# The tail of an eight-core Perceiver block: sums copied to SBUF, normed rows turned as bf16 halves, fp32 queries and keys, another order in attention and in the council stage

### Which function is being tuned?

```python
# x: (16, 64, 512); every step below works on a layer norm of x without weights
# a0: self attention, 16 heads of 32, causal, with biases
q, k, v = y @ wq + bq, y @ wk + bk, y @ wv + bv
x = x + softmax(q k^T / sqrt(32) + causal) v @ wo + bo
# mix: token shift feed forward
y_prev = concatenate([zeros, y[:, :-1]])
xr, xk = mu_r * y + (1 - mu_r) * y_prev, mu_k * y + (1 - mu_k) * y_prev
x = x + sigmoid(xr @ W_r.T) * (square(relu(xk @ W_k.T)) @ W_v.T)
# win: the council; win_states are 3 rows of the context for each token
sj = einsum((y @ Wqj.T), win_states @ Wkj.T) / sqrt(512)   # its first logit is replaced by a rule of the three
si = einsum((y @ Wqi.T), win_states @ Wki.T) / sqrt(512)
cv = w[0] * softmax(sj) @ (win_states @ Wvj.T) + w[1] * softmax(si) @ (win_states @ Wvi.T)
x = x + cv @ Wout.T * gain
# a1: self attention as a0, without the causal mask
# mlp: ternary weights
x = x + layernorm(gelu(y @ sign_fc.T)) @ sign_proj.T
```

### What does the change do?

- Sums: after the moments' first step ScalarE copies the sum from PSUM to `X`, and VectorE writes `ybuf` from `X` in two halves.
- Turning: the high 16 bits of `ybuf` are turned as bf16, half by half; the low half is made ahead of turning (`y_low`), turned as bf16 and copied by VectorE. Products with `yT` begin with the first half of the channels.
- Attention: q and k are kept in fp32 with their bias added by VectorE, the scores are one fp32 product in place of three bf16 ones, and the v product stands behind the scores. The product `four` (for the mlp's norm) stands ahead of a1, no longer inside it.
- Mix: the turned `y` is written one column aside of itself (`moved`); VectorE forms differences and both mixtures; the products `shift` and `step` are gone from TensorE and their matrices from GpSimd.
- Council: the chain of set j and that of set i follow each other, in other orders on all three engines; the first set's turned product stands ahead of the second set's rows.
- ScalarE: `abs_sum(1, 0)` to `abs_sum(1, 2)` stand ahead of a0's exponentials and `abs_sum(1, 3)` ahead of the mix product's square; the signs of `proj` stand between the council's copies; single-element activations stand ahead of the exponentials, the sigmoid and the gelus.

```diff
+                begun = part == 1
                 for at, n in enumerate(order):
                     w = low_of(key) if n == 2 else high_of(key)
                     x = xT[1] if n == 1 else xT[0]
-                    (waits[0], waits[1], lambda: wait_low(pe, key))[n]()
...
+                    if at == 1 and len(waits) == 3:
+                        waits[2]()
+                    for half in range(2):
+                        if n == 0:
+                            waits[0](half)
+                        elif half == 0:
+                            (waits[1], lambda: wait_low(pe, key))[n - 1]()
+                        for m in range(KC):
+                            sl = slice(m * P, (m + 1) * P)
+                            for k in (2 * half, 2 * half + 1):
+                                ins = pe.matmul(bank[:, sl], w[:, k, sl], x[:, k, :], start=not begun,
+                                                stop=at == 2 and half == 1 and m == KC - 1 and k == KC - 1 and part != 0)
+                                begun = True
                 return ins
...
             def turn_y(name):
-                bank = take(("y", name))
...
+                for half in range(2):
+                    bank = take(("y", name, half), False).bitcast(BF16)
+                    pe.wait_ge(y_ready, y_count(name, half))
+                    for k in (2 * half, 2 * half + 1):
+                        sl = slice(k * P, (k + 1) * P)
+                        ins = pe.transpose(bank[:, sl], high_part(ybuf)[:, sl], ident_high)
+                    ins.then_inc(banks.ready(("y", name, half)), 1)
+                return (lambda half: banks.wait_freed(pe, ("y", name, half)), lambda: banks.wait_freed(pe, ("y", name, 2)),
+                        lambda: turn_y_low(name))
+            def turn_y_low(name):
+                bank = take(("y", name, 2), False).bitcast(BF16)
+                pe.wait_ge(y_low_ready, LOW_LAYERS.index(name) + 1)
+                for k in range(KC):
+                    sl = slice(k * P, (k + 1) * P)
+                    ins = pe.transpose(bank[:, sl], y_low[:, sl], ident_high)
+                ins.then_inc(banks.ready(("y", name, 2)), 1)
...
             def attention(name):
                 n = BLOCKS[name]
-                v_bank = take((name, "v"), False)
-                pe.wait_ge(rows_loaded, 16)
-                row(v_bank, 0, 2 * n + 1, True)
                 waits = turn_y(name)
                 for x in "qk":
-                    bank = take((name, x))
+                    bank = take((name, x), False)
                     wait_loaded(pe, (name, x))
                     turned_product(bank, (name, x), yT, waits).then_inc(banks.ready((name, x)), 1)
-                wait_loaded(pe, (name, "v"))
-                product(v_bank, (name, "v"), yT, waits, first=False).then_inc(banks.ready((name, "v")), 1)
+                    waits = waits[:2]
                 for r in range(4):
...
                         for b in range(NB):
                             t = slice(S * b, S * b + S)
                             keys = slice(S * (NB * (m // 2) + b), S * (NB * (m // 2) + b) + S)
-                            for i, (lq, lk) in enumerate(((0, 0), (0, 1), (1, 0))):
-                                ins = pe.matmul(bank[half, keys], qT[lq][f, m, t], kT[lk][f, m, t], start=n == 1 and i == 0,
-                                                stop=i == 2 and (n == 1 or m >= KC - 2 and b == NB - 1))
+                            ins = pe.matmul(bank[half, keys], qf[f, m, t], kf[f, m, t], start=n == 1,
+                                            stop=n == 1 or m >= KC - 2 and b == NB - 1)
                     ins.then_inc(banks.ready(key), 1)
-                if n == 1:
...
+                v_bank = take((name, "v"), False)
+                pe.wait_ge(rows_loaded, 16)
+                row(v_bank, 0, 2 * n + 1, True)
+                wait_loaded(pe, (name, "v"))
+                product(v_bank, (name, "v"), yT, waits, first=False).then_inc(banks.ready((name, "v")), 1)
                 sum_bank = take((name, "o"), False)
...
-            for i in range(2):
...
+            for half in range(2):
+                bank = take(("y", "mix", half), False)
+                pe.wait_ge(y_ready, y_count("mix", half))
+                for k in (2 * half, 2 * half + 1):
+                    ins = pe.transpose(bank[:, k * P:(k + 1) * P], ybuf[:, k * P:(k + 1) * P], ident[:])
+                ins.then_inc(banks.ready(("y", "mix", half)), 1)
...
             waits = turn_y("win")
+            bank = take(("win", "qj"))
+            wait_loaded(pe, ("win", "qj"))
+            turned_product(bank, ("win", "qj"), yT, waits).then_inc(banks.ready(("win", "qj")), 1)
+            waits = waits[:2]
+            sum_bank = take(("win", "out"), False)
+            held.add(banks.at[("win", "out")][0])
+            residual(sum_bank)
+            bank = take(("win", "kj"), False)
+            wait_loaded(pe, ("win", "kj"))
+            product(bank, ("win", "kj"), qjT, parts_of(("win", "qj"))).then_inc(banks.ready(("win", "kj")), 1)
+            bank = take(("win", "qi"))
+            wait_loaded(pe, ("win", "qi"))
+            turned_product(bank, ("win", "qi"), yT, waits).then_inc(banks.ready(("win", "qi")), 1)
+            bank = take(("win", "ki"), False)
+            wait_loaded(pe, ("win", "ki"))
+            product(bank, ("win", "ki"), qiT, parts_of(("win", "qi"))).then_inc(banks.ready(("win", "ki")), 1)
+            cv_bank = take(("win", "cv"))
+            held.add(banks.at[("win", "cv")][0])
+            for s, x in enumerate(("vj", "vi")):
+                bank = take(("comb", s))
+                pe.wait_ge(comb_ready, s + 1)
+                turned(bank, comb[:, s]).then_inc(banks.ready(("comb", s)), 1)
+                wait_loaded(pe, ("win", x))
+                ins = turned_product(cv_bank, ("win", x), combT[s], parts_of(("comb", s)), s)
+            ins.then_inc(banks.ready(("win", "cv")), 1)
+            wait_loaded(pe, ("win", "out"))
+            product(sum_bank, ("win", "out"), aT, parts_of(("win", "cv")), first=False).then_inc(banks.ready(("win", "out")), 1)
             held.clear()
...
-            def keep_x(bank, layer):
-                act.wait_ge(y_ready, LAYERS.index(layer) + 1)
+            def keep_x(bank, nth):
+                act.wait_ge(mean_ready, nth)
                 copy(X[:], bank).then_inc(x_copied, 1)
+            def high_y(name):
+                for half in range(2):
+                    key = "y", name, half
+                    banks.wait_ready(act, key)
+                    copy(yT[0][:, 2 * half:2 * half + 2, :],
+                         bank_of(key).bitcast(BF16)[:, 2 * half * P:(2 * half + 2) * P].rearrange("p (k n) -> p k n", k=2))\
+                        .then_inc(banks.freed(key), 1)
             def attention(name):
                 n = BLOCKS[name]
-                keep_x(bank_of(("win", "out")) if n else psum[:, 7], name)
...
+                keep_x(bank_of(("win", "out")) if n else psum[:, 7], (1, 3)[n])
+                high_y(name)
+                if n == 0:
+                    for i in range(3):
+                        abs_sum(1, i)
+                else:
                     banks.wait_ready(act, "four")
                     copy(four_rows[0:4], bank_of("four")[0:4]).then_inc(banks.high("four"), 1)
                     banks.wait_high(act, "four")
                     act.sem_inc(banks.freed("four"), 1)
+                act.activation(warm[0:1], ident[0:1, 0:1], ACT.Exp)
+                for g in range(2):
+                    act.wait_ge(p_shifted, 2 * n + g + 1)
+                    act.activation(prob[:, g], prob[:, g], ACT.Exp, scale=AD ** -0.5).then_inc(p_exp, 1)
+                banks.wait_ready(act, (name, "v"))
+                copy(vf, bank_of((name, "v"))).then_inc(banks.freed((name, "v")), 1)
                 for g in range(2):
                     key = name, "pt", g
                     banks.wait_ready(act, key)
...
-                if n == 0:
...
             attention("a0")
...
+            keep_x(bank_of(("a0", "o")), 2)
+            for half in range(2):
+                key = "y", "mix", half
+                banks.wait_ready(act, key)
+                for k in (2 * half, 2 * half + 1):
+                    ins = copy(moved[:, k, :, 1:S + 1], bank_of(key)[:, k * P:(k + 1) * P].rearrange("p (b s) -> p b s", b=NB))
+                ins.then_inc(mix_moved, 1)
+                act.wait_ge(mix_moved, half + 1)
+                act.sem_inc(banks.freed(key), 1)
+            abs_sum(1, 3)
+            act.activation(warm[0:1], ident[0:1, 0:1], ACT.Sigmoid)
             act.wait_ge(k_ready, 1)
             act.activation(kactT[0], kact, ACT.Square).then_inc(ka_high, 1)
             banks.wait_ready(act, ("mix", "r"))
             act.activation(recept, bank_of(("mix", "r")), ACT.Sigmoid).then_inc(banks.freed(("mix", "r")), 1)
+            sign(1, 0)
```

(129 more changed lines are left out.)

205 lines of the change are left out of this document (57 added, 148 removed).

### Where does the old version spend its time?

How to read it: one execution, slowest core, us unless ns; L and a number is a source line. 1 busy time by engine, 2 the same in 40 slices (tenths; PEclk the granted TensorE clock), 3 DMA queues, 4 the chain that set the end, 5 groups by cost and what they waited for, 6 DMA issues and landing times.

```text
span 276.9 us, 4292 instructions; the slowest of 8 cores (267.2 to 276.9 us)
## 1 busy us (share of the span) xinstructions
PE 235.1 (85%) x1702; PEld 156.8 (57%) x1702; DVE 141.1 (51%) x292; ACT 88.5 (32%) x126; POOL 128.0 (46%) x151
## 2 busy tenths in 40 slices
PE   7496399999999999978998899296279699987995
PEld 5495399999534443428655593192067295442451
DVE  1544534646475995540381514745885515433572
ACT  2114001203878644001316718209110113313330
POOL 8810016982397498059921727949923700000000
PEclk9889588888888888885866668668758778885788
DMA  3999999998849380399999707649800000000001
GB/s 99 330 267 222 352 338 318 335 354 278 296 135 321 150 302 6 89 347 285 210 276 337 250 0 237 218 135 331 271 26 1 0 2 2 0 2 0 0 2 38
DMA packets 9492, 49.58 MB, mean 179 GB/s; under 512 B 1560, under 2 KB 2586, under 8 KB 4091
## 3 DMA queue, kind: packets, MB, share of 16 engines
q1 hardware_dynamic: 9228, 48.47, 54.2%
q0 software_dynamic: 240, 0.79, 1.7%
HBM read 48.99 MB, written 0.26 MB: 178 GB/s over the span
## 4 chain that ended last, share of the span: by engine, by line
PE 68%; DVE 14%; DMA 9%; issue 3%; ACT 3%; SPq 2%; DVEq 0%
PE psum L479 17%; PE psum L490 12%; DMA scratch<-in_ctx_t 9%; PE psum L616 5%; PE psum L654 5%; PE psum L498 5%; PE psum L854 4%; PE psum L564 3%; PE psum L880 3%; PE psum L463 2%; PE psum L747 2%; DVE ybuf L1133 1%; DVE scratch L1464 1%; PE psum L770 1%; PE psum L791 1%
## 5 line engine op out<-in xcount | busy, mean ns | idle before, releaser
L1622 POOL TENSOR_TENSOR low<-ring 128x512 bf16<-128x512 f32 x80 | 83.7, 1078 | 81.2 <-DMA ring<-in_weights 62.5
L888 ACT ACTIVATE scratch<-psum 128x512 bf16<-128x512 f32 (+4 forms) x25 | 13.3, 545 | 58.7 <-PE psum L575 20.7
L479 PE MATMUL psum<-yT,ring 128*128 128x128 bf16 x320 | 26.1, 255 | 2.4 <-ACT yT L888 1.6
L479 PEld LDWEIGHTS psum<-yT,ring 128*128 128x128 bf16 x320 | 24.3, 117 | 3.9 <-issue 2.1
L498 PE MATMUL psum<-yTf,ring 128*128 128x128 f32 x192 | 25.8, 302 | 0.8 <-ACT yTf L888 0.8
L498 PEld LDWEIGHTS psum<-yTf,ring 128*128 128x128 f32 x192 | 25.3, 217 | 1.1 <-DMA ring<-in_weights 1.0
L1622 POOL TENSOR_TENSOR scratch<-ring 128x512 bf16<-128x512 f32 x16 | 19.2, 1226 | 5.4 <-DMA ring<-in_weights 5.4
L616 PE MATMUL psum<-scratch 100*128 100x512 f32 x32 | 19.2, 699 | 0.0
L490 PE MATMUL psum<-ring,scratch 128*128 128x512 bf16 x48 | 13.8, 433 | 3.8 <-DVE scratch L1346 2.1
L564 PE MATMUL psum<-win,scratch 128*100 128x128 f32 x64 | 9.8, 328 | 7.2 <-DMA scratch<-in_ctx_t 7.2
L463 PE MATMUL psum<-ident,ybuf 128*128 128x128 f32 x20 | 4.2, 350 | 12.9 <-DVE ybuf L1133 9.7
(11 more groups left out here) (226 smaller groups left out, 432.5 us busy)
## 6 DMA issues: line engine op xcount, KB each, us to landing
ring<-in_weights SPq DMA_DIRECT2D x36, 1024.0 KB, 8.6
scratch<-in_weights SPq DMA_DIRECT2D x6, 1024.0 KB, 14.2
scratch<-in_ctx SPq DMA_DIRECT2D x2, 800.0 KB
scratch<-in_ctx_t SPq DMA_DIRECT2D x2, 800.0 KB, 20.9
X<-in_x SPq DMA_DIRECT2D x1, 256.0 KB, 3.3
win<-in_gamma SPq DMA_DIRECT2D x1, 256.0 KB, 6.1
win<-in_wkv SPq DMA_DIRECT2D x1, 256.0 KB, 9.4
tokens<-ybuf SPq DMA_DIRECT2D x1, 256.0 KB, 2.0
```

The lines of the kernel that those rows point to most:

```text
L479: ins = pe.matmul(bank[:, sl], w[:, k, sl], x[:, k, :], start=at + m + k == 0 and part != 1, stop=at == 2 and m == KC - 1 and k == KC - 1 ...
L888: return act.activation(dst, src, ACT.Copy)
L1622: ins = pool.tensor_tensor(low_of(unit)[:, k], whole(unit)[:, k], high_of(unit)[:, k], ALU.subtract)
```

### What were the times without the change?

| | before |
|---|---|
| time, median of 3 runs | 260.44 us (260.12 to 260.48) |
| profiled execution, its own span | 276.9 us on core 4, the slowest (267.2 to 276.9 us over the cores) |
| mean granted TensorE clock, core 4 | 0.770 |
| busy: TensorE, weight load, VectorE, ScalarE, GpSimd | 85%, 57%, 51%, 32%, 46% |
| chain that ended last | TensorE 68%, VectorE 14%, DMA 9%, issue 3%, ScalarE 3% |
| end of the last product before a0 | 120.9 us |
| first exponential of a0 on ScalarE | 140.46 us |
| a0's output product | 149.73 to 153.05 us |
| product `mix` k | 163.01 to 166.16 us |
| product `mix` v | 169.45 to 172.64 us |
| council: first product to last product | 179.46 to 216.21 us |
| a1: first product to output product's end | 220.95 to 247.48 us |
| mlp: first product to the last | 252.47 to 273.56 us |

### What did the forecast say?

It took the tail as a chain over TensorE and VectorE, with half-clocked products behind each layer norm. About 17 us of gains, less a0's wait for column sums, left 10 us: 250.5 us, range 245 to 257.

### Faster or slower?

New time over old: 1.058, so slower.

| | before | changed kernel |
|---|---|---|
| time, median | 260.44 us (260.12 to 260.66, 5 runs) | 275.44 us (274.62 to 277.30, 5 runs) |
| ratio | | 1.058, interval 1.054 to 1.063 |
| profiled span, slowest core | 276.9 us; 259.5 us in a second profile | 275.3 us |
| busy: TensorE, VectorE, ScalarE, GpSimd | 214.5, 139.7, 88.6, 126.4 us (second profile) | 214.9, 151.1, 85.0, 134.6 us |

The change made the kernel 15 us slower. Now and then an execution runs longer at a lower granted clock, and the first profile of before caught one (0.81 in busy stretches, span 276.9 us).

A forecast was written before the change was run, and what follows sets the result against it.

The forecast's parts named there:

- a0 ends about 3 us later than before, not 4 earlier: In a0, the exponential, due near 137 us, waits for ScalarE's last column sum, ending near 144 to 145 us.
- some 20 us: Ahead of a0's exponentials: the proj weight transfers, issued at 120.9 to 122.0 us, land this long after their issue.
- way to a slower kernel: In a0 the third transfer comes 6 us later still; cold clocks and VectorE's longer council order eat the rest: 262 us.
- altogether about 17 us: Whole tail: the gains from layer norms, mix, a0, a1 and council together, before the wait in a0 is taken off.
- Mlp, 1.2 us less expected: The mlp's layer norm, one of four before a product: writing and turning by halves in bf16 saves 1.2 us.
- Layer norms, 1.2 us less each: Four layer norms before products: ybuf written and turned by halves in bf16, 1.2 us less each, 5 us together.
- Mix, 3.7 us less: In mix, the shift's products, 6.70 us of TensorE at clock 0.54, go; VectorE's steps take perhaps 2.5 us.
- The colder clock: In mix, the k product starts on a colder TensorE clock; this was counted within the 3.7 us less.
- Council, 3 us less: Council bound by VectorE, 9.83 of 11.10 us in its middle; first set's product runs under second set's rows.
- v behind the scores and `four` ahead of a1, 4.4 us less in a1: In a1, the v product (3.15 us) leaves the way to the scores and a 4.29 us product leaves a1.

### Why was the prediction wrong?

The prediction was 250.5 us, 10 us faster: 17 us of gains against 7 given back by a wait in a0. The time was 275.4 us, 15 us slower. The sign was wrong because the wait was named but priced too low, and because the gains were hardly there. Of the 25 us between forecast and result some 9 are the wait's price in a0 and some 17 are gains that didn't come in the other four stages.

**The main cause is the wait of a0's exponentials for weight transfers.** ScalarE takes its instructions in order, and the change put the column sums of three `proj` weights, which are needed only two stages later, ahead of the exponentials. The third weight landed 28.3 us after its issue on the profiled core, and from the layer norm to the first exponential it took 30.4 us in place of 18.1. This move made alone in the kernel before cost 13.7 us (274.5 us, ratio 1.055; 11.5 us by its two shortest runs), against 15.0 for the whole change. Undone in the changed kernel it took 9.8 us off a0 and 5.2 off the timed median (270.2 us). The five stages together fell by 9.4 us; the two profiled executions lay 9 us apart and the medians 5.2, so the size of this step is between the two.

**The step that failed first: "a0 ends about 3 us later than before, not 4 earlier".** It measured 12 us later. The mechanism was right and the size was not, for two reasons. I took "some 20 us" from the median landing of four transfers, one of which was issued in an empty queue much later; the one that counts is the last of three, while the DMA engines' share was 0.96 to 1.02, and it took 28.3 us. That is 8 of the 9 us. And I compared it with an exponential from a profile whose TensorE ran at 0.81, 19.5 us after the layer norm; the transfers didn't slow down with that clock (the longest landing of this part took 25.7 us in the first profile and 27.0 in the second), while at full clock the exponential came 18.3 us after the layer norm. That is 1.2 us more of wait. The prediction's own way to a slower kernel was a third transfer 6 us later still, 262 us; it came 8 us later, and the time was 275.4, because the gains failed as well.

**The gains, "altogether about 17 us".** The terms as they stand add up to 18.6 us (5 + 3.7 + 2.5 + 4.4 + 3), not 17. Outside a0 the stages show +3.9 us in place of some -13.

- *Mlp, 1.2 us less expected.* It took 3.8 us more. I had not followed the order of TensorE there: the two row products had moved from ahead of the turned `y` to behind it. With them moved back, in a kernel that had the sums behind the softmax and v ahead of the scores, the stage fell from 26.5 to 21.7 us, the timed median by 4.4 us. This is the second cause of the outcome, shown by that run. That the stage then equals the one before, and isn't shorter, shows that the earlier start was spent again: the chain has a wait of the first product for the low half, 0.44 us of turning and 0.44 of VectorE's copy.
- *Layer norms, 1.2 us less each.* The halves are quick only when GpSimd is silent. `ybuf` is now written from SBUF, not from PSUM. In the mlp, where GpSimd has no work left, a half takes 0.42 us and two 0.74; in mix, the council and a1, beside its subtractions, two halves took 1.8 to 2.3 us against 0.82 for the whole from PSUM before, GpSimd at work or not. The timeline shows it, the council first with VectorE and GpSimd side by side, then the mlp without GpSimd:

```profile
177.39 4.57 POOL L1700 TENSOR_TENSOR low<-ring 128x512 bf16<-128x512 f32 x4
177.82 1.80 DVE L1184 TENSOR_SCALAR ybuf<-X,small 128x256 f32<-128x256 f32 x2
179.65 1.41 DVE L1189 TENSOR_TENSOR y_low<-ybuf 128x512 bf16<-128x512 f32 x1
...
249.31 0.74 DVE L1184 TENSOR_SCALAR ybuf<-X,small 128x256 f32<-128x256 f32 x2
250.08 0.69 DVE L1189 TENSOR_TENSOR y_low<-ybuf 128x512 bf16<-128x512 f32 x1
```

  `y_low` takes 1.41 us beside GpSimd and 0.69 us in the mlp. The Trainium skill, "SBUF — State Buffer", section "Who interferes with whom", says that VectorE and GpSimd share a port pair under an exclusive lock: a VectorE instruction in a two-port mode, or with two SBUF inputs beside a reading GpSimd, waits until the other's instruction ends. The trace agrees for these lines: the same shapes take more than twice (1.80 against 0.74 us) and twice as long (1.41 against 0.69) with GpSimd at work, and the excess, 0.7 to 1.1 us, is of the length of one of its subtractions (4.57 us for four). No run here took GpSimd's work away, so this cause is argued from the traces and not tested.
- *Mix, 3.7 us less.* It came to 0.3. The way to the k product did get shorter (from the layer norm's start 5.8 us in place of 8.5), but the product then took 4.53 us at a granted clock of 0.61 where before, straight behind the shift products, it took 2.68. The colder clock was named in the prediction and priced too low: it gave back 1.9 of the 2.7 us. The shift products had brought the clock up (eight matmuls of one line took 2.05 us first and 0.89 a little later). With the column sums moved back behind a0's softmax, GpSimd was at work in this stretch and VectorE's steps took 1.62 and 2.07 us in place of 0.51 and 0.62: mix was 20.1 us, 1.7 over before.
- *Council, 3 us less.* It took 1.5 more. The second set's rows cost 4.07 us (1.23, 1.42 and 1.42), written to SBUF beside GpSimd, against 0.68 to 0.77 a step with PSUM on one side before, and two of the four ternary steps (2.24 and 3.12 us) stand on VectorE's path where one did.
- *v behind the scores and `four` ahead of a1, 4.4 us less in a1.* a1 came out 1.1 us shorter in the median, 3.4 on the three cores whose v product ran at full clock. Putting v back ahead of the scores cost 2.3 to 3.7 us in a1, cores of the same clock compared, so this step of the sum was right in kind. In a0, expected 2.5 us shorter by it, it gave nothing: with the wait for the transfers taken away, the new order made TensorE the path there, 14 us in a file, with v at 5.23 us and half clock.

That the clock follows what TensorE did before is also what the Trainium skill, "TensorE: Matmul & The Clock Gate", section "What's actually happening", states: a clock gate halves the array's rate after idle time. The mix stage agrees, 4.53 us against 2.68 for the same 48 matmuls, behind a stretch in which TensorE was busy for 1.32 of 5.80 us. With the sums moved behind a0's softmax, the clock fell to 0.50 behind the scores after no more than 0.87 us of idle time; with v put back ahead of the same fp32 scores, and no idle time before them, they ran at 1.00.

If both misplaced pieces were put back and v left behind the scores, the tail's five stages (a0, mix, council, a1, mlp), each from the run that has it, would add up to 32.4 + 20.1 + 41.8 + 25.6 + 21.7 = 141.6 us, an estimate by parts and not a run, against 140.1 before; with 27.9 us for a1, as the changed kernel has it, 143.9. By this estimate the two misplaced pieces of work explain most of the slowdown, and what is left of the change gains nothing. The timed medians support less: 5.2 us for the sums and 4.4 for the row products, of 15.0, and the only kernel that was run with both put back, which also has v ahead of the scores, is still 2.4% over before.

### What carries over to other kernels?

Work moved ahead in an engine's order brings its waits with it: price the latest landing among the transfers that it needs, the last one in the full queue and not the median, against the moment at which the next critical instruction is due, both counted from the same event and at the same clock. When steps leave TensorE, price its next products at the lower clock, and when a VectorE operand moves from PSUM to SBUF, look at what GpSimd does in that stretch. After any reordering read each engine's order once from end to end; two small fp32 products in the wrong place cost 4 us here. And look at all cores before a stage's length is put down to an edit: the same a1 took 25.6 us on some cores and 28.9 on others, by the clock that TensorE had in one product.

### What did the runs show of the hardware?

- A TensorE that is almost always busy can lose its clock: over the fp32 score products (64 columns, 32 rows) with ScalarE's column sums moved behind the softmax, 16 of them went from 0.73 to 1.17 us, the granted clock was 0.69 on average and 0.50 in the busy 7.2 us behind. The bf16 scores before, half as many again, took 0.65 us per bank, and their stretch shows 1.00; so does that of the fp32 scores straight behind v. It differs by core: in a1 of one execution v took 5.3 us on two cores, 4.5 on one and 2.6 to 2.8 on five.
- One execution of the unchanged kernel had a span of 276.9 us at a top clock of 0.81, and another 259.5 us at 1.00. Transfers kept their pace in both (longest landing 25.7 and 27.0 us), so a wait for a transfer looked shorter in the first, here by 1.2 us.
- A VectorE instruction on SBUF took 0.42 us alone and up to 1.14 us beside GpSimd (128x256, fp32); the same work from PSUM took 0.82 us for twice the width in either case.
